# Moving the second score pass half a turn nearer to the first in a perceiver layer

## The edit

The second pass of a half starts at step 8 of turn `h = n + 2` and ends at step 7 of turn `n + 3`; before, it filled turn `n + 3`. So it runs half a turn earlier. All halves take the unit order that only the last two had. The outputs of step 1 are now groups 4 to 7 of half `h - 4` and groups 0 to 3 of half `h - 3`. They are added together by one VectorE instruction at step 6. The loop in the tail is left with 24 units. The context load goes from SyncE's queue, at the end of even turns, to ScalarE's queue, at step 1 of odd turns. The K loads of both groups of heads wait for the end of the units of half `h - 3`. The factors are loaded between the two groups of K loads. After the loop, the gate's integers are loaded ahead of the last factors and of the query down-projection's weights. The gate's transposes come three units later (units 24, 25, 28, 29), and the transposes of the inverse sums come at unit 17 in place of unit 8.

```diff
--- before.py
+++ after.py
@@ -220,9 +220,10 @@
         tile_banks = [ps_tile[:, 0, :], ps_tile[:, 1, :], ps_out[:, 1, :]]
-        def unit_bank(h, s):
-            return (ps_proj if h > HALVES and s % 4 >= 2 else ps_unit)[:, s % 2, :]
+        def unit_bank(n, s):
+            more = STEPS * n + s >= STEPS * (HALVES - 2) + STEPS // 2
+            return (ps_proj if more and s % 4 >= 2 else ps_unit)[:, s % 2, :]
         tokens_landed = sem("tokens_landed")
@@ -434,15 +435,24 @@
             return n >= HALVES - 2
-        def unit_place(n, s):
-            return (s % 2, s // 8, s % 8 // 2) if late(n) else (*pair_of(s), s % KT)
+        def unit_at(h, s):
+            return (h - 3, s + STEPS // 2) if s < STEPS // 2 else (h - 2, s - STEPS // 2)
+        def unit_place(s):
+            return s % 2, s // 8, s % 8 // 2
         def unit_slot(n, jp, a, kt):
-            return (STEPS * n + (8 * a + 2 * kt + jp if late(n) else 8 * jp + 4 * a + kt)) % SLOTS
+            return (STEPS * n + 8 * a + 2 * kt + jp) % SLOTS
         def out_bank(n, a):
             return 1 if n == HALVES - 2 or n == HALVES - 1 and a == 1 else 0
+        def out_place(n, a):
+            return a if late(n) else (2 * (n % 2) + a) // 2
         @block.sync
@@ -503,10 +513,19 @@
                     ).then_inc(rows_stored, 16)
+                def spread_factors():
+                    done = h - 2
+                    sync.wait_ge(rows_landed[eta], 32 * (2 * m + (r - 2) // 2 + 1))
+                    sync.wait_ge(rows_stored, 16 * (done + 1))
+                    for a in range(2):
+                        spread_row(rows_dram, 2 * eta + a, alpha_landed[eta])
                 if in_range(h, 0, HALVES - 1):
                     for late in range(2):
-                        need(sync, unit_scored, STEPS * (h - 3) + 8 * (late + 1) if h >= KEPT else 0)
+                        if late == 1 and in_range(h, 2, HALVES + 1):
+                            spread_factors()
+                        need(sync, unit_scored, STEPS * (h - 2) if h >= KEPT else 0)
                         sync.wait_ge(k_hi_made, 2 * h + 2)
@@ -525,29 +544,19 @@
                     load_ones(2)
-                if r % 2 == 0 and in_range(h, 2, HALVES - 4):
-                    nxt = h // 2 + 1
-                    sync.wait_ge(v_projected, KT * (nxt - 1))
-                    sync.dma_start(ctx_raw[nxt % 2][:], ctx[nxt]).then_inc(ctx_landed[nxt % 2], 16)
-                if in_range(h, 2, HALVES + 1):
-                    done = h - 2
-                    sync.wait_ge(rows_landed[eta], 32 * (2 * m + (r - 2) // 2 + 1))
-                    sync.wait_ge(rows_stored, 16 * (done + 1))
-                    for a in range(2):
-                        spread_row(rows_dram, 2 * eta + a, alpha_landed[eta])
-                if h == HALVES:
-                    sync.wait_ge(v_projected, 2 * (HALVES - 2))
-                    sync.dma_start(wo_sb[:], wo).then_inc(wo_landed, 16)
-                    sync.wait_ge(k_projected, 2 * HALVES)
-                    sync.dma_start(down_sb[0][:], wq_down).then_inc(q_down_landed, 16)
                 if h == HALVES + 1:
...
                     load_integers(0, gate_q)
+                if in_range(h, HALVES, HALVES + 1):
+                    spread_factors()
+                if h == HALVES:
+                    sync.wait_ge(v_projected, 2 * (HALVES - 2))
+                    sync.dma_start(wo_sb[:], wo).then_inc(wo_landed, 16)
+                if h == HALVES + 1:
+                    sync.wait_ge(k_projected, 2 * HALVES)
+                    sync.dma_start(down_sb[0][:], wq_down).then_inc(q_down_landed, 16)
             halves(sync, half)
@@ -686,15 +695,15 @@
                 for s in range(STEPS):
-                    if in_range(h, 3, LAST):
-                        unit = STEPS * (h - 3) + s
+                    n, us = unit_at(h, s)
+                    if 0 <= n < HALVES:
+                        unit = STEPS * n + us
                         act.wait_ge(unit_scored, unit + 1)
...
                         if old >= 0:
-                            group = old % STEPS // 2 if late(old // STEPS) else old % 8
-                            act.wait_ge(pair_used, 8 * (old // STEPS) + group + 1)
-                        nc.scalar.activation(probs[:, unit % SLOTS, :], unit_bank(h, s),
+                            act.wait_ge(pair_used, old // 2 + 1)
+                        nc.scalar.activation(probs[:, unit % SLOTS, :], unit_bank(n, us),
                                              ACT.Exp).then_inc(unit_exped, 1)
@@ -713,6 +722,11 @@
                         nc.scalar.activation(stats[:, 4:6, :], diffs[:], ACT.Exp).then_inc(diffs_exped, 1)
+                    if s == 1 and r % 2 == 1 and in_range(h, 3, HALVES - 3):
+                        nxt = h // 2 + 1
+                        act.wait_ge(v_projected, KT * (nxt - 1))
+                        nc.scalar.dma_start(ctx_raw[nxt % 2][:], ctx[nxt]).then_inc(ctx_landed[nxt % 2], 16)
             halves(act, half)
@@ -903,6 +917,23 @@
             v_copy(0, 0, 0, 0)
+            def add_batch(h):
+                chunks = slice(1, 3) if h % 2 == 0 else slice(0, 4, 3)
+                dve.wait_ge(pair_used, KT * (2 * (h - 3) + 1))
+                dve.wait_ge(out_scaled, 2 * (h - 3) + 1)
+                nc.vector.tensor_tensor(o_acc[:, chunks, :], o_acc[:, chunks, :],
+                                        ps_out[:, 0, :].rearrange("p (c t) -> p c t", c=2), ALU.add
+                                        ).then_inc(out_added, 2)
+            def add_chunk(n, a):
+                dve.wait_ge(pair_used, KT * (2 * n + a + 1))
+                dve.wait_ge(out_scaled, 2 * n + a + 1)
+                chunk, place = 2 * (n % 2) + a, out_place(n, a)
+                nc.vector.tensor_tensor(o_acc[:, chunk, :], o_acc[:, chunk, :],
+                                        ps_out[:, out_bank(n, a), T * place:T * (place + 1)], ALU.add
+                                        ).then_inc(out_added, 1)
             def add_out(half_done):
@@ -958,8 +989,12 @@
                                                 ALU.subtract).then_inc(max_lo_made, 1)
-                    if s == 3 and in_range(h, 4, HALVES + 1):
-                        add_out(h - 4)
+                    if s == 6 and h == 3:
+                        add_chunk(0, 0)
+                    if s == 6 and in_range(h, 4, HALVES):
+                        add_batch(h)
+                    if s == 3 and h == HALVES + 1:
+                        add_chunk(HALVES - 3, 1)
                     if s == 1 and in_range(h, 2, HALVES + 1):
@@ -1256,13 +1291,12 @@
                 last.then_inc(done, 1)
-            def score_unit(h, s):
-                n = h - 3
-                jp, a, kt = unit_place(n, s)
+            def score_unit(n, s):
+                jp, a, kt = unit_place(s)
                 for j in range(2):
                     head = HG * a + 2 * jp + j
-                    last = nc.tensor.matmul(unit_bank(h, s)[:, T * j:T * (j + 1)],
+                    last = nc.tensor.matmul(unit_bank(n, s)[:, T * j:T * (j + 1)],
                                             k_stack[n % KEPT][0:ROWS + 2, head, P * kt:P * (kt + 1)],
@@ -1287,15 +1321,15 @@
                                          ).then_inc(tile_scored, 1)
-                    if in_range(h, 3, LAST):
-                        unit = STEPS * (h - 3) + s
-                        if s == 0:
-                            pe.wait_ge(rows_landed[(r - 3) % 2], 32 * (2 * m + (r - 3) // 2 + 1))
-                            if isinstance(h, int) and h == 3:
+                    n, us = unit_at(h, s)
+                    if 0 <= n < HALVES:
+                        if us == 0:
+                            pe.wait_ge(rows_landed[n % 2], 32 * (n // 2 + 1))
+                            if n == 0:
                                 pe.wait_ge(ones_landed, 16 * KEPT)
-                        need(pe, unit_exped, unit - 1)
-                        score_unit(h, s)
+                        need(pe, unit_exped, STEPS * n + us - 1)
+                        score_unit(n, us)
                     if s < 8 and in_range(h, 1, HALVES - 1):
@@ -1305,21 +1339,25 @@
                     if s == 1 and in_range(h, 4, HALVES):
-                        output(h - 4, 0, 2 * KT)
+                        output(h - 4, KT, 2 * KT)
+                    if s == 1 and in_range(h, 3, HALVES):
+                        output(h - 3, 0, KT)
             def output(n, first, end):
-                need(pe, out_added, 2 * (n if out_bank(n, first // KT) == 0 and not late(n) else 0))
+                need(pe, out_added, 2 * n + 1 if first == KT and not late(n) else 0)
                 pe.wait_ge(v_made, KT * (n // 2 + 1))
...
                     elif g == first:
-                        pe.wait_ge(unit_exped, STEPS * n + 8 + (4 if end == KT else 8))
+                        pe.wait_ge(unit_exped, STEPS * n + 2 * end)
                     for j in range(HG):
```

(29 more changed lines are left out.)

## The program it belongs to

```python
q = (query @ w_q.T).reshape(B, T_q, 16, 32)
k = (kv_source @ w_k.T).reshape(B, T_kv, 16, 32)
v = (kv_source @ w_v.T).reshape(B, T_kv, 16, 32)
attn = jax.nn.softmax(jnp.einsum('bqhd,bkhd->bhqk', q, k) * scale, axis=-1)
out = jnp.einsum('bhqk,bkhd->bqhd', attn, v).reshape(B, T_q, D_MODEL)
return out @ w_o.T
...
gate = jnp.einsum('bsh,ih->bsi', xq, _weight_fake_quant(w_gate))
```

## The kernel as it stood

| what | before |
|---|---|
| median of 3 runs | 2393.4 us |
| the profiled execution's own time | 2387.14 us |
| its span in the trace | 2385.3 us |
| TensorE (PE) busy | 2358.5 us, 99% |
| ScalarE (ACT) busy | 1924.8 us, 81% |
| VectorE (DVE) busy | 1708.9 us, 72% |
| GpSimd (POOL) busy | 498.6 us, 21% |
| chain that ended last | PE 94%, issue 3% |
| granted TensorE clock | 1.00 from 60 to 2220 us; 0.91 in 20 to 40, 0.83 in 40 to 60, 0.83 in 2220 to 2240 |
| the last half's statistics: store issued, reload issued | 2225.80, 2227.32 us |

### Its profile

How to read it: one execution, slowest core, us unless ns; L and a number is a source line. 1 busy time by engine, 2 the same in 40 slices (tenths; PEclk the granted TensorE clock), 3 DMA queues, 4 the chain that set the end, 5 groups by cost and what they waited for, 6 DMA issues and landing times.

```text
span 2385.3 us, 48204 instructions
## 1 busy us (share of the span) xinstructions
PE 2358.5 (99%) x16570; PEld 1852.7 (78%) x16574; DVE 1708.9 (72%) x3493; ACT 1924.8 (81%) x4939; POOL 498.6 (21%) x589
## 2 busy tenths in 40 slices
PE   8999999999999999999999999999999999999998
PEld 6777787787787787787777877877877877877575
DVE  6777777777777777777777777776777777767446
ACT  4888888888888888888888888888888888888626
POOL 1131131131131131132122122122122122111000
PEclk9999999999999999999999999999999999999999
DMA  6544444444544444444444444444444444443600
GB/s 180 136 105 109 129 105 105 131 104 104 134 103 106 127 110 106 116 121 107 113 122 108 111 120 112 107 117 119 103 122 115 107 121 113 105 119 91 247 29 10
DMA packets 180059, 271.53 MB, mean 114 GB/s; under 512 B 60854, under 2 KB 93622, under 8 KB 172390
## 3 DMA queue, kind: packets, MB, share of 16 engines
q1 hardware_dynamic: 174758, 263.73, 41.7%
q10 hardware_dynamic: 5056, 4.72, 0.7%
HBM read 104.30 MB, written 9.03 MB: 48 GB/s over the span
## 4 chain that ended last, share of the span: by engine, by line
PE 94%; issue 3%; DVE 1%; ACT 1%; DMA 1%; POOL 1%; SPq 0%; DVEq 0%; POOLq 0%; ACTq 0%
PE ps_proj L1212 22%; PE ps_proj L1245 22%; PE ps_unit L1265 15%; PE ps_out L1322 15%; PE ps_tile L1286 10%; PE ps_out L1286 5%; DMA ctx_raw<-in_ctx 1%; PE ps_unit L1439 1%; PE ps_out L1439 1%; PE ps_tile L1342 0%; PE ps_proj L1439 0%; PE ps_tile L1439 0%; POOL ctx_lo L609 0%; POOL ctx_hi L602 0%; ACT att L756 0%
## 5 line engine op out<-in xcount | busy, mean ns | idle before, releaser
L697 ACT ACTIVATE probs<-ps_unit 128x512 f32<-128x512 f32 x1552 | 930.3, 600 | 344.5 <-PE ps_unit L1265 344.0
L930 DVE TENSOR_REDUCE block_neg_max<-ps_tile 128x1 f32<-128x512 f32 x1046 | 720.6, 689 | 342.4 <-PE ps_tile L1286 316.0
L706 ACT ACTIVATE ps_tile<-ps_tile,block_neg_max 128x512 f32<-128x512 f32 x1046 | 698.3, 668 | 6.4 <-DVE block_neg_max L930 6.3
L1265 PEld LDWEIGHTS ps_unit<-q_stack,k_stack 98*128 98x128 f32 x3104 | 589.4, 191 | 133.9 <-ACT probs L697 5.1
L1265 PE MATMUL ps_unit<-q_stack,k_stack 98*128 98x256 f32 x3104 | 627.6, 284 | 1.3 <-ACT probs L697 1.3
L626 POOL TENSOR_TENSOR o_acc<-o_acc,alpha_cols 128x256 f32<-128x256 f32 x196 | 140.3, 736 | 1707.6 <-DMA alpha_cols<-rows 1685.6
L930 DVE TENSOR_REDUCE block_neg_max<-ps_out 128x1 f32<-128x512 f32 x522 | 359.8, 689 | 169.7 <-PE ps_out L1286 156.6
L1286 PE MATMUL ps_tile<-k_stack,q_stack 96*128 96x512 f32 x1046 | 423.4, 405 | 5.7 <-DMA k_stack<-k_lo 2.4
L1322 PE MATMUL ps_out<-probs,v_sb 128*32 128x256 f32 x6272 | 361.9, 382 | 0.0
L706 ACT ACTIVATE ps_out<-ps_out,block_neg_max 128x512 f32<-128x512 f32 x522 | 348.3, 667 | 3.8 <-DVE block_neg_max L930 3.8
L1322 PEld LDWEIGHTS ps_out<-probs,v_sb 128*32 128x32 f32 x6272 | 193.5, 110 | 153.2 <-issue 35.9
(11 more groups left out here) (202 smaller groups left out, 2213.5 us busy)
## 6 DMA issues: line engine op xcount, KB each, us to landing
k_stack<-k_hi SPq DMA_DIRECT2D x782, 128.0 KB, 2.4
ctx_raw<-in_ctx SPq DMA_DIRECT2D x49, 1024.0 KB, 5.2
k_stack<-k_lo SPq DMA_DIRECT2D x392, 128.0 KB, 2.4
alpha_cols<-rows SPq DMA_DIRECT2D x196, 128.0 KB
weight_raw<-in_w_gate_up SPq DMA_DIRECT2D x22, 256.0 KB, 4.5
turned_stats<-stats_t SPq DMA_DIRECT2D x98, 48.0 KB, 4.8
q_stack<-turned_stats SPq DMA_DIRECT2D x196, 8.0 KB, 2.0
integer_weights<-weight_int ACTq DMA_DIRECT2D x22, 128.0 KB, 2.0
```

What stands on the lines that cost most here:

```text
L697: nc.scalar.activation(probs[:, unit % SLOTS, :], unit_bank(h, s), ACT.Exp).then_inc(unit_exped, 1)
L706: nc.scalar.activation(tile_banks[tile % 3], tile_banks[tile % 3], ACT.Exp, bias=block_neg_max[:, eta, tile_column(s):tile_column(s) + 1], ...
L930: nc.vector.tensor_reduce(block_neg_max[:, (r - 1) % 2, tile_column(s):tile_column(s) + 1], tile_banks[tile % 3], AX.X, ALU.max, negate=Tr ...
L1265: last = nc.tensor.matmul(unit_bank(h, s)[:, T * j:T * (j + 1)], k_stack[n % KEPT][0:ROWS + 2, head, P * kt:P * (kt + 1)], q_stack[0:ROWS ...
```

## Forecast, written ahead of the run

TensorE was taken to bound the kernel: 3.8 us leaves the tail and returns in the fill, so the 1.48 us wait and perhaps a few tenths of slow-clock work give 1.5 to 3 us less: 2391 us, range 2385 to 2404.

## On the chip

The edit hardly moved the run time (+0.18%).

| what | before | after |
|---|---|---|
| median of 20 runs each | 2392.53 us | 2395.9 us |
| ratio after to before, 95% interval | | 1.0018 (1.001 to 1.0025) |
| lowest and highest run | 2387.39, 2395.63 us | 2388.67, 2402.24 us |
| span of the profiled execution | 2385.3 us | 2391.9 us |
| VectorE busy | 1708.9 us | 1783.7 us |

The account below looks back on a forecast made before the run.

Parts of the forecast that it names:

- one wait that would go: Tail: the transposes of the inverse sums waited 1.48 us for VectorE and now come nine units later, so this is won.
- no wait for the reloaded maxima: Middle of the loop: row maxima must be in q_stack by the middle of the turn; the faster chain is just enough.
- The step that failed: Middle of the loop: K loads and context load leave the store's queue, so the chain to the reload gains 2 to 4 us.
- The rival: Loop: context load beside the store stalls TensorE 0.5 us every second turn, about 2415 us; slower by over 0.3%: 0.22.
- The moved work: Tail to first turns: eight score units and four output groups move; tail gives up 3.8 us, fill pays 3.8 us back.

## Looking back

### Why the prediction was wrong

The prediction was 2391 us, a gain of 1.5 to 3 us, about 1.5 us of it from one wait that would go, with no wait for the reloaded maxima. Measured was 2395.9 us against 2392.53 us, ratio 1.0018 (1.001 to 1.0025). The stated range, 2385 to 2404 us, holds that time, but the kernel became slower and not faster.

**The step that failed.** The prediction said that the context load "leaves that queue", that store and reload would gain 2 to 4 us, and that this would be just enough for the new deadline at step 8 of the turn. It took the other queue for another road. It is not. In the odd turns, of which all but the last two have a context load, the time from the issue of the store to that of the reload fell by 1.0 us only (median 6.5 us before, 5.4 us after), and the longest grew from 7.0 to 8.0 us. With the context load issued behind the reload the median was 2.3 us and the longest 3.6 us. In turn 3 the 1 MB load was issued on ScalarE's queue at 69.56 us, the 48 KB store on SyncE's at 70.88, and the store took 8.0 us, where it took 2.9 us without the context load beside it. The reload landed late, TensorE waited 2.37 us for it, and the granted clock averaged 0.61 from 82 to 84 us and 0.54 from 84 to 86 us, right behind the wait. Turn 3 took 26.1 us, and with the context load issued behind the reload 20.6 us.

How much time the store had can be worked out from the traces. TensorE asks for the reloaded rows 9.85 us after VectorE began the transpose of the statistics (turns 33, 37 and 81; 9.65 us in turn 39), and 8.7 us after it in turn 3. The transpose, the issues and the reload itself take 3.0 us of that, which leaves the store about 6.8 us, and 5.7 us in turn 3 (an estimate from these numbers). Five of the 49 stores of odd turns took longer than that: 8.0 us in turn 3, and 7.1, 7.4, 7.0 and 7.2 us in turns 33, 37, 39 and 81. In just these five turns TensorE waited for the reload, 4.1 us in all; before the change it never did.

**The main cause of the slowdown** is this meeting of the 1 MB context load with the small transfers whose deadline had just been halved. Four runs bear on it. With the context load issued behind the reload on the same queue, no wait for the reload was left, and the ratio fell from 1.0018 to 1.0007 (0.9997 to 1.0017). With the load moved two steps later on ScalarE's queue it fell to 1.0005 (0.9994 to 1.0016), with 1.6 us of such waits left. With only the load of turn 3 moved so, it was 1.0008 (0.9998 to 1.0018). With a second megabyte on ScalarE's queue beside the store there were 46 such waits, 53.8 us in all, and the kernel took 2462.6 us. The intervals of the first three overlap with that of the change, so their ratios alone don't prove it. What shows the meeting as a cause is that the waits fall on just the turns that lost time, go when the load moves and come in nearly every odd turn when the traffic is doubled. How many of the 4.3 us it costs on average is known only roughly: 2.4 to 3.1 us by these ratios, 5 to 8 us in the profiled execution (3 to 5 us up to turn 5, and about 2.4 us after). The rest of the 4.3 us is not explained.

The Trainium skill, "DMA: Bandwidth & Descriptors", section "Issuing engines are not separate DMA queues", says that transfers started from different engines run on the same 16 DMA engines and interleave. The traces agree: the store of turn 3 took 2.9 us without the context load beside it, and 8.0 us with it.

**The rival** that the prediction named had the right mechanism and too large a size. It priced 48 stalls of 0.5 us, 24 us in all. Most odd turns met the deadline with about 1.4 us to spare (5.4 us for 6.8; the loop from turn 5 to 99 lost 2.4 us), and turn 3 lost most: it is a short turn, 19.5 us for 22.5 before the change, as fewer outputs are ready to be computed there, and its step 8 comes 1.15 us sooner after the transpose of the statistics (8.7 us for 9.85). The prediction had looked at the deadline only in the middle of the run.

**The move to the other queue is harmful even alone.** In the kernel before, with nothing changed but the context load put on ScalarE's queue at step 1, the time rose to 2397.01 us for 2391.25, ratio 1.002 (1.0008 to 1.0031). There the load ran beside the K loads of 128 KB, behind which it had stood in their own queue: one took 8.3 us, VectorE waited 14 times for them in the trace from 300 to 2200 us (10.7 us), and passed the delay on to ScalarE and TensorE. The change moves the K loads to an earlier place in the turn, mostly out of the load's way (VectorE waited for one once, 1.2 us, between 90 and 2200 us), and puts a tighter deadline on the store in their stead.

**The moved work** was right. The prediction took 3.8 us out of the tail and put the same into the first turns. In the four kernels with the load of turn 3 out of the way the fill took 2.5 to 4.7 us more than before. The tail of the change took 3.6 us less: 3.8 us of work and the wait of 1.48 us for the inverse sums, which was indeed saved, less a new wait of 2.2 us, make 3.1 us.

**A term that was missing:** the load of the query weights, 2 MB, now goes out in the tail, ahead of the up weights' integers, and TensorE waited 2.2 us for these. With that load put back (and the context load moved two steps later) this wait was gone, as SyncE issued the integers' load 4.8 us sooner after its last milestone; they still took 9.8 us to land (10.3 in the change, 6.2 before). But the kernel's time did not fall: ratio 1.0006 (0.9995 to 1.0017), at a mean granted clock of 0.9932 for 0.9947.

In the profiled execution the sum closes: 7.8 us in the fill (2.5 to 4.7 of it moved work) and 2.4 us in the loop, less 3.6 us in the tail, is the 6.6 us between the spans. With the context load behind the reload the span was 2383.5 us, 1.8 us under the kernel before. That this is the gain that the prediction promised is partly luck: the fill cost 2.5 us in place of 3.8, the tail gave 3.7 us in place of 5.3 (3.8 and 1.48), a wait of 2.0 us for the integers was still there, and the execution was the fastest of 12. Over the 12 runs the kernel was no faster than before, and what holds it there was not found.

### What to carry to other kernels

A transfer moved to another engine's queue still shares the DMA engines with everything else, and it gives up the order that a single queue kept. Before a bulk load is moved, list the small transfers that will be in flight beside it and the slack of each; where one has a deadline, issue the bulk load behind it, on the same queue. The place counts more than the queue: with the load ahead of the store the median was 6.5 us on the store's own queue and 5.4 us on the other, and with the load behind the reload 2.3 us. And when a change shortens a deadline, check it in the first and last turns as well, where turns can be shorter than in the middle (19.5 us for 22.5 here).

When a pass is pulled nearer in a pipeline that is full of work, the work taken out of the tail is paid back in the fill (here 3.8 us of work out of the tail, and 2.5 to 4.7 us more in the fill). What can be won is waits, and work that ran at the lower clock.

### What the runs showed of the hardware

- A 48 KB store took 1.5 us alone, 2.9 us right behind K loads in its own queue, and 8.0 us with a 1 MB load on another queue besides; a 128 KB load took 8.3 us in place of 2.4. A second megabyte on the other queue raised the longest store only from 8.0 to 8.6 us, but the median of the odd turns from 5.4 to 7.7 us. The Trainium skill, "DMA: Bandwidth & Descriptors", section "Queues, rings and completion order", says that each DMA engine goes round the queues that have work for it and takes a whole packet from one before the next. The two numbers fit that: a fuller queue makes the sharing last longer, and adds little where it lasted already. No run here shows the turns themselves.
- The spread of the runs of one kernel goes with the granted clock. Of the kernel before, the three of 35 runs with a mean clock of 0.997 took 2386.0 to 2387.2 us, and the eight with 0.993 took 2393.6 to 2397.1 us. That spread is more than twice the effect studied here. In two of the eight profiled executions (the one with the query weights loaded early and the one with the doubled traffic) the clock was at 0.5, that is 1.2 GHz for 2.4, for 10 us and more behind a wait of 1.7 us for ScalarE, and from the first latent projection on the first of them took 5 us more than the kernel before. The same wait in the other six had no such stretch behind it.
